# An mLSTM layer's closing norms: half of them on GpSimd beside the end of the loop, and router products by halves

**Trace summary.** The page is one execution under the profiler, slowest core; times in us unless marked ns, Lnnn a source line. Parts: engine busy times, 40 slices in busy tenths (PEclk is TensorE's granted clock), DMA queues, the critical chain, the costliest instruction groups (busy, mean ns, idle before and its releaser), DMA issues.

```text
span 478.3 us, 8053 instructions
## 1 busy us (share of the span) xinstructions
PE 332.5 (70%) x3040; PEld 206.8 (43%) x3041; DVE 255.4 (53%) x829; ACT 157.6 (33%) x275; POOL 104.0 (22%) x132
## 2 busy tenths in 40 slices
PE   1930166729895651994788655788787879999992
PEld 0530144516684430783466452134344454444461
DVE  3589744487568960462737766687583174000005
ACT  4698111103353030451120342125567624211220
POOL 1059998000000018678100003400000000000000
PEclk9975555566799575899689969558999999999998
DMA  8998300050000102510100061600400000000001
GB/s 143 251 204 185 102 19 19 18 175 1 0 2 10 69 6 76 157 33 8 40 1 2 1 100 25 68 10 10 59 3 2 2 1 1 0 1 0 0 0 44
DMA packets 33557, 22.11 MB, mean 46 GB/s; under 512 B 7191, under 2 KB 31135, under 8 KB 33328
## 3 DMA queue, kind: packets, MB, share of 16 engines
q1 hardware_dynamic: 32048, 20.41, 20.2%
q0 software_dynamic: 928, 1.06, 0.7%
q10 hardware_dynamic: 544, 0.14, 0.1%
HBM read 15.65 MB, written 4.60 MB: 42 GB/s over the span
## 4 chain that ended last, share of the span: by engine, by line
PE 53%; DVE 22%; SPq 8%; DMA 7%; issue 5%; ACT 2%; POOL 2%; DVEq 0%; ACTq 0%; POOLq 0%
PE ps L1832 11%; SPq L235 6%; PE ps L1552 4%; PE ps L355 4%; PE ps L1587 3%; DVE work L409 3%; PE ps L1575 3%; PE ps L1075 2%; DMA xNe<-in_x 2%; PE ps L578 2%; DVE ps L416 2%; PE ps L1259 2%; PE ps L1065 2%; PE ps L374 2%; PE ps L914 2%
## 5 line engine op out<-in xcount | busy, mean ns | idle before, releaser
L355 PE MATMUL ps<-cb 128*128 128x256 bf16 (+1 forms) x153 | 33.4, 386 | 41.9 <-DMA xs_scr<-xNe,pos 13.4
L1832 PE MATMUL ps<-work,arena 128*128 128x512 f32 x128 | 55.1, 592 | 0.0
L1654 ACT ACTIVATE work<-ps 128x512 f32<-128x512 f32 x64 | 36.2, 597 | 37.8 <-PE ps L1575 37.6
L1707 DVE TENSOR_REDUCE mS<-ps 128x2 f32<-128x512 f32 x64 | 40.2, 680 | 11.6 <-PE ps L1552 11.6
L355 PEld LDWEIGHTS ps<-cb 128*128 128x128 bf16 x154 | 18.3, 122 | 56.2 <-issue 16.2
L1832 PEld LDWEIGHTS ps<-work,arena 128*128 128x128 f32 x128 | 24.3, 190 | 30.6 <-issue 30.6
L348 DVE TENSOR_TENSOR zN<-ps,xNe 128x512 f32<-128x512 f32 x4 | 2.7, 686 | 63.0 <-PE ps L1841 59.7
L383 ACT COPY xT<-ps 128x512 f32<-128x512 f32 x10 | 5.8, 587 | 77.8 <-PE ps L374 77.8
L1023 POOL DMA_INDIRECT xs_scr<-xNe,pos x8 | 7.9, 988 | 97.3 <-DVE pos L1132 95.1
L1858 ACT ACTIVATE work<-ps,fsc 128x512 f32<-128x512 f32 x16 | 10.3, 688 | 45.9 <-PE ps L1832 45.9
L590 PE MATMUL ps<-cst,zN 32*128 32x32 f32 x64 | 5.2, 406 | 27.7 <-ACT work L489 27.7
(11 more groups left out here) (304 smaller groups left out, 739.2 us busy)
## 6 DMA issues: line engine op xcount, KB each, us to landing
w<-in_w SPq DMA_DIRECT2D x1, 1792.0 KB, 16.6
w<-in_w SPq DMA_DIRECT2D x2, 896.0 KB, 10.0
xs_scr<-zero SPq DMA_DIRECT2D x1, 1354.5 KB, 12.8
arena<-xs_scr SPq DMA_DIRECT2D x3, 451.5 KB, 4.8
arena<-in_h1T SPq DMA_DIRECT2D x1, 1024.0 KB, 5.5
arena<-in_h2T SPq DMA_DIRECT2D x1, 1024.0 KB, 7.7
work<-in_b SPq DMA_DIRECT2D x1, 896.0 KB, 4.4
k_scr<-work SPq DMA_DIRECT2D x4, 192.0 KB, 2.4
```

Source lines behind the costliest of these rows:

```text
L355: e.matmul(ps[:, bank, 0:cols], ident_bf, cb[:, P:P + cols], start=True, stop=True)
L1654: e.activation(Pb[:, t % 8, :], ps[:, lbank(t), :], ACT.Exp).then_inc(ap_sb, 1)
L1707: e.tensor_reduce(mS[:, b % 2, 4 * hp + f:4 * hp + f + 3:2], ps[:, SBANK[s % 3], :].rearrange("p (h k) -> p h k", h=2), AX.X, ALU.max, neg ...
L1832: i = e.matmul(ps[:, j % 8, :], wt[:, k, m * P:(m + 1) * P], src[:, blk, k, :], start=(k == 0), stop=(k == 3))
```

**Starting point.**

| | before |
| --- | --- |
| time, median of 3 runs | 478.7 us (477.23 to 485.11) |
| the profiled execution's own time | 480.43 us |
| its span | 478.3 us |
| busy PE / DVE / ACT / POOL | 332.5 / 255.4 / 157.6 / 104.0 us |
| share of the chain that ended last: PE / DVE / ACT / POOL | 53% / 22% / 2% / 2% |
| mean granted clock of TensorE | 0.814 |

**Reference program.**

```python
# mLSTM (q = x, k = v = ctx): log_D from the gates, causal, m = max over a row of log_D
D = jnp.exp(log_D - m)
C = qk / sqrt(DH) * D
normalizer = jnp.maximum(jnp.abs(jnp.sum(C, axis=-1, keepdims=True)), jnp.exp(-m))
h = einsum('bhst,bhtd->bhsd', C / (normalizer + 1e-6), vh)
mean = jnp.mean(h, axis=-1, keepdims=True)               # over the 32 of a head
var = jnp.mean((h - mean) ** 2, axis=-1, keepdims=True)
h_norm = (h - mean) * rsqrt(var + 1e-05) * outnorm_scale  # head norm
x = layernorm(x + h_norm)                                # over 128, eps 1e-05
# mixture of experts
logits = x @ router_w                                    # 128 x 14
assignments = argmax(logits)
...
```

**Patch.** A head norm no longer multiplies by the scale on VectorE: GpSimd does it, out of `aN` into `zN`, for each sequence. For tiles 0 to 3 (sequences 0 and 1) GpSimd also computes the variance with its epsilon, the inverse root as a power of -0.5, the multiplication by it, the residual and the layer norm's output; VectorE takes the layer norm's statistics for them. Tiles 4 to 7 stay on VectorE. The normaliser's absolute value and maximum are taken in two operations instead of three. TensorE turns tiles 0 to 3 and makes their router products before it turns tiles 4 to 7, with fillers at other places: 26 ahead of the first half and 6 between the halves, instead of 36 ahead of both.

```diff
@@ -714,7 +715,12 @@
         o_sb = sem("o_sb")
         t_ps = sem("t_ps")
         h_sb = sem("h_sb")
+        norm_half = sem("first_half_dve")
+        pool_half = sem("first_half_pool")
         NXH = NB * XH
+        HX = NT * XH // 2
+        SHIFTED = (1, 2, 4, 5)
+        SCALED = (1, 2, 7, 8)
         maxima_began = []
 
         def pool_mlstm(e):
@@ -724,6 +730,33 @@
             e.memset(m3[:, :], 0.0).then_inc(va_ok, 1)
             e.wait_ge(ld_ctx, 48)
             e.tensor_copy(Va[:, :, :, 0:XD], ctxN[:, :, :].rearrange("p n (h k) -> p n h k", k=XD)).then_inc(va_ok, 1)
+
+            def by_scale(b):
+
+                n = slice(2 * b, 2 * b + 2)
+                e.wait_ge(norm_half, SHIFTED[b])
+                e.tensor_tensor(zN[:, n, :], aN[:, n, :], ons[:, :].unsqueeze(1).broadcast_to([P, 2, D]),
+                                ALU.mult).then_inc(pool_half, 1)
+
+            by_scale(0)
+            by_scale(1)
+            e.wait_ge(norm_half, 3)
+            e.tensor_scalar(rs_v[:, 0:HX], hs1[:, 0:HX], 1.0 / XD, LN_EPS, ALU.mult, ALU.add).then_inc(pool_half, 1)
+            e.wait_ge(pool_half, 3)
+            e.tensor_tensor(rs_y[:, 0:HX], rs_v[:, 0:HX], K("mhalf").broadcast_to([P, HX]), ALU.pow).then_inc(pool_half, 1)
+            e.wait_ge(pool_half, 4)
+            z32 = zN[:, 0:4, :].rearrange("p n (h k) -> p (n h) k", k=XD)
+            e.tensor_tensor(z32, z32, rs_y[:, 0:HX].unsqueeze(2).broadcast_to([P, HX, XD]), ALU.mult).then_inc(pool_half, 1)
+            e.wait_ge(pool_half, 5)
+            e.tensor_tensor(zN[:, 0:4, :], zN[:, 0:4, :], xN[:, 0:4, :], ALU.add).then_inc(pool_half, 1)
+            by_scale(2)
+            by_scale(3)
+            e.wait_ge(norm_half, 6)
+            e.tensor_tensor(rs_y[:, 0:4], rs_v[:, 0:4], K("mhalf").broadcast_to([P, 4]), ALU.pow).then_inc(pool_half, 1)
+            e.wait_ge(pool_half, 9)
+            for n in range(4):
+                e.tensor_scalar(xN[:, n, :], zN[:, n, :], mv[:, n, 0:1], rs_y[:, n:n + 1],
+                                ALU.subtract, ALU.mult).then_inc(ln_out, 1)
 
         def dve_gate_weights(e):
             e.wait_ge(ld_w1, 80)
@@ -788,9 +821,8 @@
             def normalise(b):
                 e.wait_ge(t_ps, b + 1)
                 tt = ps[:, 5, :].rearrange("p (f h k) -> p f h k", f=HALVES, h=XH)
-                done(e.tensor_copy(nrm_s[:, :, 0:XH], tt[:, :, :, XD]))
-                done(e.scalar_tensor_tensor(nrm_a[:, :, 0:XH], nrm_s[:, :, 0:XH], -1.0, nrm_s[:, :, 0:XH], ALU.mult, ALU.max))
-                done(e.tensor_tensor(nrm_a[:, :, 0:XH], nrm_a[:, :, 0:XH], enm[:, :, XH * b:XH * b + XH], ALU.max))
+                done(e.tensor_tensor(nrm_s[:, :, 0:XH], tt[:, :, :, XD], enm[:, :, XH * b:XH * b + XH], ALU.max))
+                done(e.scalar_tensor_tensor(nrm_a[:, :, 0:XH], tt[:, :, :, XD], -1.0, nrm_s[:, :, 0:XH], ALU.mult, ALU.max))
                 done(e.tensor_scalar(nrm_a[:, :, 0:XH], nrm_a[:, :, 0:XH], 1e-6, None, ALU.add))
                 done(e.reciprocal(nrm_s[:, :, 0:XH], nrm_a[:, :, 0:XH]))
                 e.tensor_tensor(aN[:, 2 * b:2 * b + 2, :].rearrange("p f (h k) -> p f h k", k=XD), tt[:, :, :, 0:XD],
@@ -807,13 +839,16 @@
                     e.wait_ge(h_sb, b + 1)
                     done(e.tensor_reduce(hs1[:, q], g32[:, q, :], AX.X, ALU.add))
                     done(e.tensor_scalar(hs1[:, q], hs1[:, q], 1.0 / XD, None, ALU.mult))
-                    done(e.tensor_tensor(g32[:, q, :], g32[:, q, :], hs1[:, q].unsqueeze(2).broadcast_to([P, G // NB, XD]),
-                                         ALU.subtract))
+                    e.tensor_tensor(g32[:, q, :], g32[:, q, :], hs1[:, q].unsqueeze(2).broadcast_to([P, G // NB, XD]),
+                                    ALU.subtract).then_inc(norm_half, 1)
+                    e.wait_ge(norm_half, SHIFTED[b])
                 else:
                     done(e.tensor_tensor(b32[:, q, :], g32[:, q, :], g32[:, q, :], ALU.mult))
-                    done(e.tensor_reduce(hs1[:, q], b32[:, q, :], AX.X, ALU.add), wait=False)
-                    n = slice(b * NT // NB, (b + 1) * NT // NB)
-                    done(e.tensor_tensor(aN[:, n, :], aN[:, n, :], ons[:, :].unsqueeze(1).broadcast_to([P, NT // NB, D]), ALU.mult))
+                    i = e.tensor_reduce(hs1[:, q], b32[:, q, :], AX.X, ALU.add)
+                    if b == 1:
+                        i.then_inc(norm_half, 1)
+                    else:
+                        done(i)
 
             e.wait_ge(em_ok, 1)
             for k in range(NXH):
@@ -827,11 +862,25 @@
             normalise(NB - 1)
             for part in range(2):
                 head_norm(NB - 1, part)
-            done(e.tensor_scalar(rs_v[:, 0:G], hs1[:, 0:G], 1.0 / XD, LN_EPS, ALU.mult, ALU.add))
-            rsqrt(rs_v[:, 0:G], G)
-            done(e.tensor_tensor(g32, g32, rs_y[:, 0:G].unsqueeze(2).broadcast_to([P, G, XD]), ALU.mult))
-            done(e.tensor_tensor(zN[:, :, :], aN[:, :, :], xN[:, :, :], ALU.add))
-            layer_norm(zN, xN, ln_out)
+            e.wait_ge(pool_half, 6)
+            for n in range(4):
+                done(e.bn_stats(stats[:, n, :], zN[:, n, :]), wait=(n == 3))
+            for n in range(4):
+                done(e.bn_aggr(mv[:, n, :], stats[:, n, :]), wait=(n == 3))
+            e.tensor_scalar(rs_v[:, 0:4], mv[:, 0:4, 1], LN_EPS, None, ALU.add).then_inc(norm_half, 1)
+
+            late = slice(HX, G)
+            done(e.tensor_scalar(rs_v[:, late], hs1[:, late], 1.0 / XD, LN_EPS, ALU.mult, ALU.add))
+            rsqrt(rs_v[:, late], G - HX, HX)
+            e.wait_ge(pool_half, SCALED[3])
+            z32 = zN[:, 4:, :].rearrange("p n (h k) -> p (n h) k", k=XD)
+            done(e.tensor_tensor(z32, z32, rs_y[:, late].unsqueeze(2).broadcast_to([P, G - HX, XD]), ALU.mult))
+            done(e.tensor_tensor(zN[:, 4:, :], zN[:, 4:, :], xN[:, 4:, :], ALU.add))
+            norm_stats(zN, False, 4, NT)
+            e.wait_ge(ln_out, NT + 4)
+            for n in range(4, NT):
+                e.tensor_scalar(xN[:, n, :], zN[:, n, :], mv[:, n, 0:1], rs_y[:, n:n + 1],
+                                ALU.subtract, ALU.mult).then_inc(ln_out, 1)
 
         def act_mlstm(e):
             e.wait_ge(gf_ok, 1)
@@ -954,7 +1003,17 @@
         phases["act"].append(act_mlstm)
         phases["dve"].append(dve_mlstm)
         phases["pe"].append(pe_mlstm)
-        turn(1)
+
+        def pe_turn_by_halves(e):
+            idle_beside_norm(e, 2, 3, 14, 26)
+            pe_turn(xN, ln_out, NT, halves=(0,))
+            e.wait_ge(ld_moe, 16 * 6)
+            EARLY["pe_router"](e, 0)
+            idle_beside_norm(e, 2, 3, -13, 6)
+            pe_turn(xN, ln_out, NT, halves=(1,))
+
+        phases["pe"].append(pe_turn_by_halves)
+        phases["act"].append(lambda e: act_turn(xT))
 
 
 
@@ -1029,13 +1088,15 @@
                                      ys[:, s, :], None, bounds_check=T - 1, oob_is_err=False).then_inc(ys_out, 16)
             EARLY["pool_clear"](e)
 
+        def pe_router(e, half):
+            e.wait_ge(xt_sb, 3 + half)
+            for n in range(4 * half, 4 * half + 4):
+                m = e.matmul(ps[:, 4, E * n:E * (n + 1)], xT[:, n * P:(n + 1) * P], wr[:, :], start=True, stop=True)
+            if half:
+                m.then_inc(lg_ps, 1)
+
         def pe_moe(e):
-            e.wait_ge(ld_moe, 16 * 6)
-            for n in range(NT):
-                if n % 4 == 0:
-                    e.wait_ge(xt_sb, 3 + n // 4)
-                m = e.matmul(ps[:, 4, E * n:E * (n + 1)], xT[:, n * P:(n + 1) * P], wr[:, :], start=True, stop=True)
-            m.then_inc(lg_ps, 1)
+            EARLY["pe_router"](e, 1)
             e.wait_ge(oh_ok, 1)
 
             for c in range(2):
@@ -1166,6 +1227,7 @@
                     layer_norm(zN, xN, ln_out, True, n - 3, n + 1)
 
         phases["sync"].append(sync_moe)
+        EARLY["pe_router"] = pe_router
         phases["pool"].append(pool_moe)
         phases["act"].append(act_moe)
         phases["dve"].append(dve_moe)
```

More of the change, by code:

```diff
@@ L56, in const_table @@
         "ident": (p == q),
+        "mhalf": np.full((P, 1), -0.5),
         "bones": (p // DH == q // DH),
```

**Outcome.** Slower: a run takes 0.72% more time than it did.

The changed kernel took 482.34 us (median of 20 runs, 478.81 to 490.26) against 479.22 us before (20 runs, 476.02 to 485.11). The ratio, which leaves disturbed runs out where the medians don't, is 1.0072, with a 95% interval from 1.0049 to 1.0096: about 3.4 us slower.

A forecast was written before the change was run, and what follows sets the result against it. VectorE alone was taken to set the time from the mLSTM loop's last copy to the layer norm's last output, with serial work behind; the terms summed to -3.3 us, giving 475.5 us, between 473.3 and 478.2.

The forecast's parts named there:

- the router half that moves ahead: Behind the layer norm: half of the router's 1.93 us moves ahead, of which about 0.5 was exposed, so -0.5 us.
- six fillers: TensorE between the halves: the six filler matmuls may hold the last transposes a little, +0.4 us.
- -1.1 + 1.35 - 1.2 - 1.2 - 1.1: VectorE: normaliser copies and scale multiplications -1.1, statistics ahead +1.35, multiplication and residual -1.2, later statistics -1.2, four outputs -1.1.
- slack: GpSimd's part is long but has slack: ready near 150, VectorE asks about 155; outputs near 159, TensorE turns after 162.
- The way to slower that was named: GpSimd's power function takes some 8 us each time; VectorE waits 2.7 us, kernel ends near 482.4 us; no separate chance.
- what the stretch loses comes off the span: Stretch behind the loop is wholly on the chain of waits and what follows is serial, so its -3.3 us shortens the span.

**Why the prediction was wrong.**

The forecast was 475.5 us, 3 us faster; measured was about 3.4 us slower, ratio 1.0072 (1.0049 to 1.0096), though within the 2% that had been given 0.93. Two pieces of the changed stretch are told apart here: VectorE's part, from the mLSTM loop's last weighted score to the last layer-norm output, and the tail, from there to the router's first reduction.

**Main cause: TensorE's tail lost the upper clock.** The forecast took the tail from the rows of before, where the granted clock had come up to 1.00 just ahead of transposes and router, and changed it by -0.5 us for the router half that moves ahead and +0.4 for six fillers: -0.1 in all. It measured +4.0: in the changed kernel the granted clock was 0.50 there, and the tail took 6.53 us instead of 2.53. That is the step that failed: the durations of matmuls were carried over without the clock that belonged to them. With 60 more fillers (matmuls without a use) in TensorE's idle stretch ahead, and nothing else changed, the clock stayed at 1.00, the tail took 2.79 us and the kernel 477.57 us, ratio 0.9989 (0.9953 to 1.0026). The gain is in the stretch: the two pieces together fell from 24.76 to 21.05 us, while from the router's first reduction to the first scatter of expert outputs it took 27.50 us with the fillers and 27.40 without. The same kind of fillers on the kernel before took 0.35 us off these two pieces and nothing off the time (0.9997, 0.9958 to 1.0035). So the gain of 0.8% (1.0072 to 0.9989), 4 us, is the clock that the change had lost, not a merit of fillers.

Why the clock stayed down is shown in part. Before, TensorE was idle for 6.71 us, the last 28 of the fillers behind that ran for 6.01 us without a pause, and at their end the clock was up. After, it was idle for 7.35 us, the fillers came in pieces of 3.04, 0.39 and 2.86 us, and the clock did not rise. With the order undone 20 fillers ran for 4.56 us without a pause and the clock rose, though the idle time was 8.71 us; with GpSimd's multiplication and residual cut to a few columns the pieces were as after, the idle time 5.71 us, and the clock rose as well, for part of the tail. So both the broken run and the longer idle time may have a share; each of these is one execution, and the two were not separated.

**VectorE's part: mis-sized by 2.2 us.** Forecast were -3.25 us (-1.1 + 1.35 - 1.2 - 1.2 - 1.1), measured -1.0 (19.25 to 18.23). GpSimd was counted as free since its results had slack, which they had, though they came later than forecast (the last output at 164.04 us instead of near 159). Its operations took VectorE's time instead: 1.02 us for an operation of 0.17, 1.28 for one of 0.42, and 0.75 and 0.82 us for the multiplication and addition by halves, put at 0.61 each. With GpSimd's two wide operations cut to a few columns VectorE's part fell to 16.60 us, within 0.6 us of the forecast. In the kernel's time this share isn't shown: with the fillers, the kernel with the cut took 1.0004 of before and the one without it 0.9989.

**The order by halves: a gain forecast, none there.** Half the router ahead was to bring 0.5 us against 0.4 for fillers. At the upper clock the tail took 2.79 us, 0.26 more than before. The order is not the main cause either: with it undone the kernel took 481.58 us, ratio 1.0070 (1.0019 to 1.0120).

**The way to slower that was named** was a slow power function that makes VectorE wait. It took 2.94 us on 16 columns and 1.02 on 4, where 8 had been put from no row, and nobody waited for it; but by delaying GpSimd's wide operations to 151.33 it set where they met VectorE.

**What stays open.** With the order undone, the profiled stretch was as short as before (21.86 us against 21.78) and the kernel still 0.7% slower, 3.3 us. So in that kernel the length of the stretch does not account for the time. Of the 3.3 us its trace shows 0.45 behind the router, where 27.90 us passed to the first scatter of expert outputs, against 27.45. Over the runs that the ratio counts the mean granted clock was 0.812, against 0.818 for the runs of before beside it, but which part of the kernel ran slower isn't shown. The spans of the two profiled executions, before and after the change, differ by 1.7 us only, since the one of after had a clock of 0.98 from 240 to 280 us and the one of before 0.87; that is one execution each.

The forecast also held that what the stretch loses comes off the span. With fillers and the cut the stretch shortened to 19.39 us, 2.4 less than before, and the time did not follow (1.0004, 0.9969 to 1.0038). A part of that can be seen: in the profiled execution the clock fell right behind the router, the four products of the sort took 1.20 us instead of 0.70, and to the first scatter of expert outputs 27.88 us passed against 27.45. With fillers on the kernel before it was 29.04, as the clock was 0.50 from 192 to 196 us too, where the experts begin (0.71 without them). The cut also gives the router other values, whose effect on the time was not measured. The rest is not explained.

**What to carry to other kernels.**

Durations of matmuls in a trace belong to the granted clock beside them: when a change moves fillers or leaves TensorE idle for longer, read the clock of that stretch before taking a row's time over, and price the tail at both levels. Work moved to an idle engine isn't free because its results are early: ask which VectorE operations it will run beside. Here a square with two SBUF inputs and a small operation with one were held up by GpSimd's wide operations, and a reduction was not. Splitting a turn into halves brought nothing here even at the upper clock: the tail took 2.79 us against 2.53, with six fillers of 0.81 us between the first half's router products and the last transposes.

**What the runs showed of the hardware.**

GpSimd's power function took 2.94 us for 128x16 and 1.02 us for 128x4, about 0.16 us more for each further column; the multiplication of 128x512 behind it took 1.05. Four outputs of 128x128 by a two-step tensor_scalar took 3.32 us on GpSimd and 1.11 on VectorE.

The hold between VectorE and GpSimd went both ways: GpSimd's addition took 1.44 us when it began beside a subtraction on VectorE, and VectorE's square 1.28 when it began beside that addition. With GpSimd's multiplication cut from 512 columns to 32 (1.05 to 0.25 us), VectorE's operation on 8 columns beside it took 0.22 us instead of 1.02. The power function held nobody up: VectorE's operations beside it, from 149.18 to 150.94, took what they took before; none of them had two SBUF inputs.

At the lower clock a router product took 0.23 us (1.86 for 8) and at the upper 0.12 (1.93 for 16 before the change).
